# Attention layers of a graph network: transposes between the last banks, divide and ELU per bank, largest f2 from PSUM

## The edit

Between G1a, G1b and G1c, TensorE turns the first chunk of the next input ahead of the last bank's sums instead of after them. After these sums it turns the second chunk, multiplies the first, turns the third, and multiplies the second and third; before, both the first and the second were multiplied before the third was turned. VectorE divides and completes the ELU of one bank before it goes to the next; before, it divided one bank ahead.

In the head of all five scored layers the largest f2 of the last bank is read from PSUM, with one VectorE operation more, and ScalarE's copy of this bank waits for it. The exponents and their exponentials are made in two separate steps, so that the first factor can be spread before the second is there. The first probability tile is made in pieces of 384, 640 and 384 columns instead of 512, 512 and 384. Of the last chunk's value matmuls only the last tile waits for the sum of the inputs. The dummy matmuls of the head go to bank 0.

```diff
+    FIRST_PIECES = [(0, SLOTS * P), (SLOTS * P, 2 * BANK - SLOTS * P), (2 * BANK, NP - 2 * BANK)]
...
+            def turn_tiles(tiles, c):
+                for t in range(CHUNKS[c][0] // P, sum(CHUNKS[c]) // P):
+                    m = pe.transpose(ps[:, ROW_BANKS + c, (t % TPB) * P:(t % TPB + 1) * P], tiles[:, t, :], ident[:])
+                m.then_inc(rows_made, 1)
...
-                    if c == NCH - 1:
-                        pe.wait_ge(sum_made, g + 1)
                     for t in range(CHUNKS[c][0] // P, sum(CHUNKS[c]) // P):
+                        if t == NT - 1:
+                            pe.wait_ge(sum_made, g + 1)
...
                 if g:
-                    keep_clock(HEAD_KEEP, NG - 1)
-                pe.wait_ge(factors_made, a + 1)
+                    keep_clock(HEAD_KEEP, 0)
+                pe.wait_ge(bases_made, a + 1)
...
+                    if first:
+                        pe.wait_ge(prob_made, probs + min(bank + 1, NCH))
                     for t in range(t0, t0 + n):
-                        if first and t % TPB == 0:
-                            pe.wait_ge(prob_made, probs + t // TPB + 1)
...
                 for bank in range(NG):
+                    if bank == NG - 1:
+                        ahead_of_last_bank()
                     for j in range(NT - TAIL, NT):
...
-            attention(1)
             for i in range(2):
+                use = values(2 + i)
+
                 def wait_chunk(c):
 
                     tiles = sum(CHUNKS[c]) // P
                     pe.wait_ge(elu_made, NG * (i + 1) + -(-tiles // SLOTS))
-                rows_from_tiles(hp, wait_chunk, values(2 + i), used_early=2)
-                attention(2 + i)
+
+                def first_rows():
+                    wait_chunk(0)
+                    turn_tiles(hp, 0)
+
+                attention(1 + i, first_rows)
+                wait_chunk(1)
+                turn_tiles(hp, 1)
+                use(0)
+                wait_chunk(2)
+                turn_tiles(hp, 2)
+                use(1)
+                use(2)
+            attention(3)
...
                 for b, t0, n in GROUPS:
                     act.wait_ge(wh_made, NG * g + b + 1)
+                    if alpha is not None and b == NG - 1:
+                        act.wait_ge(f2_top_made, SCORED.index(g) + 1)
                     act.activation(wh[:, t0:t0 + n, 1:VW + 1], tiles_in(b, n, VW), ACT.Copy).then_inc(wh_copied, 1)
...
-                act.activation(factors[:], exponents[:], ACT.Exp, scale=1.0 - alpha).then_inc(factors_made, 1)
+                act.activation(factors[:, 0, :], exponents[:, 0, :], ACT.Exp, scale=1.0 - alpha).then_inc(bases_made, 1)
+                act.wait_ge(shifts_made, a + 1)
+                act.activation(factors[:, 1, :], exponents[:, 1, :], ACT.Exp, scale=1.0 - alpha).then_inc(ratios_made, 1)
...
-                dve.wait_ge(wh_copied, NG * (g + 1))
                 f2, minus_f1 = wh[:, :, AW], wh[:, :, AW + 1]
-                link(dve.tensor_reduce(f2_top[:], f2[:, 0:NT - 1], AX_X, ALU.max))
-                dve.tensor_tensor(f2_top[0:LAST, :], f2_top[0:LAST, :], f2[0:LAST, NT - 1:NT], ALU.max).then_inc(f2_top_made, 1)
+                dve.wait_ge(wh_copied, NG * (g + 1) - 1)
+                link(dve.tensor_reduce(f2_top[:], f2[:, 0:GROUPS[-1][1]], AX_X, ALU.max))
+                dve.wait_ge(wh_made, NG * (g + 1))
+                last_f2 = tiles_in(NG - 1, 2, VW)[:, :, D]
+                link(dve.tensor_tensor(f2_top[:], f2_top[:], last_f2[:, 0:1], ALU.max))
+                dve.tensor_tensor(f2_top[0:LAST, :], f2_top[0:LAST, :], last_f2[0:LAST, 1:2], ALU.max).then_inc(f2_top_made, 1)
                 dve.wait_ge(f2_top_turned, a + 1)
                 dve.tensor_reduce(f2_max[:], ps[:, MISC, 0:P], AX_X, ALU.max).then_inc(f2_max_made, 1)
                 dve.wait_ge(f2_max_made, a + 1)
-                dve.tensor_scalar(exponents[:, 0, :], minus_f1, f2_max[:, 0:1], 0.0, ALU.subtract, ALU.min)
+                dve.wait_ge(wh_copied, NG * (g + 1))
+                dve.tensor_scalar(exponents[:, 0, :], minus_f1, f2_max[:, 0:1], 0.0, ALU.subtract,
+                                  ALU.min).then_inc(exponents_made, 1)
                 dve.scalar_tensor_tensor(exponents[:, 1, :], f2, f2_max[:, 0:1], real[:], ALU.subtract,
-                                         ALU.mult).then_inc(exponents_made, 1)
-                dve.wait_ge(factors_made, a + 1)
-                for c, (c0, w) in enumerate(CHUNKS):
+                                         ALU.mult).then_inc(shifts_made, 1)
+                dve.wait_ge(ratios_made, a + 1)
+                for c, (c0, w) in enumerate(FIRST_PIECES):
...
                 if then is None:
-                    divide(0)
                     for b in range(NG):
-                        if b + 1 < NG:
-                            divide(b + 1)
+                        divide(b)
                         elu(b)
```

More of the change, by code:

```diff
@@ L287, in build @@
         exponents_made = sem("exponents_made")
-        factors_made = sem("factors_made")
+        bases_made = sem("bases_made")
+        shifts_made = sem("shifts_made")
+        ratios_made = sem("ratios_made")
         node_scale_made = sem("node_scale_made")
@@ L603, in turn_masks, with rows_from_tiles @@
                     m.then_inc(mask_turned, 1)
-            def rows_from_tiles(tiles, wait_chunk, use, used_early=1):
-                for c, (c0, w) in enumerate(CHUNKS):
+            def turn_tiles(tiles, c):
+                for t in range(CHUNKS[c][0] // P, sum(CHUNKS[c]) // P):
+                    m = pe.transpose(ps[:, ROW_BANKS + c, (t % TPB) * P:(t % TPB + 1) * P], tiles[:, t, :], ident[:])
+                m.then_inc(rows_made, 1)
+            def rows_from_tiles(tiles, wait_chunk, use):
+                for c in range(NCH):
                     wait_chunk(c)
-                    for t in range(c0 // P, (c0 + w) // P):
-                        m = pe.transpose(ps[:, ROW_BANKS + c, (t % TPB) * P:(t % TPB + 1) * P], tiles[:, t, :], ident[:])
-                    m.then_inc(rows_made, 1)
+                    turn_tiles(tiles, c)
                     if c == 1:
-                        for early in range(used_early):
-                            use(early)
-                for c in range(used_early, NCH):
+                        use(0)
+                for c in range(1, NCH):
                     use(c)
@@ L645, in values, with attention @@
                 return use
-            def attention(g):
+            def attention(g, ahead_of_last_bank=lambda: None):
                 name, alpha = GATS[g]
```

## The computation

```
Wh = h @ W                       # 1354 x 128
f1, f2 = Wh @ a[:128], Wh @ a[128:]
e   = leaky_relu(f1 + f2.T)      # 1354 x 1354
att = softmax(where(adj > 0, e, -big), axis=1)
return elu(att @ Wh)
```

## Baseline

| | |
|---|---|
| time, median of 3 | 600.91 us (600.41 to 601.09) |
| profiled execution: its own time, its span | 604.46 us, 602.7 us |
| TensorE matmul busy | 487.7 us (81%) |
| VectorE busy | 330.1 us (55%) |
| ScalarE busy | 185.9 us (31%) |
| share of TensorE's sums (L671) in the chain that ended last | 21% |

### One profiled run, no edit

How to read it: one execution, slowest core, us unless ns; L and a number is a source line. 1 busy time by engine, 2 the same in 40 slices (tenths; PEclk the granted TensorE clock), 3 DMA queues, 4 the chain that set the end, 5 groups by cost and what they waited for, 6 DMA issues and landing times.

```text
span 602.7 us, 9969 instructions
## 1 busy us (share of the span) xinstructions
PE 487.7 (81%) x3459; PEld 400.6 (66%) x3459; DVE 330.1 (55%) x979; ACT 185.9 (31%) x442; POOL 154.5 (26%) x252
## 2 busy tenths in 40 slices
PE   1628997999998989979979997987898548877770
PEld 1527976899887978969647775955796525544440
DVE  3825874734265848558655357057587564333333
ACT  3923016443405032050146634023502303222222
POOL 5910012000010000000110004025402037777770
PEclk9998997999989999999989998978999559899995
DMA  8920000011010000000001100067000201111004
GB/s 307 302 53 0 2 0 10 19 35 28 17 28 2 1 1 1 1 0 1 2 0 27 29 2 0 1 207 213 1 1 1 96 8 28 38 34 49 27 16 142
DMA packets 22687, 26.05 MB, mean 43 GB/s; under 512 B 5194, under 2 KB 18194, under 8 KB 22644
## 3 DMA queue, kind: packets, MB, share of 16 engines
q1 hardware_dynamic: 19124, 21.19, 10.9%
q0 software_dynamic: 3232, 4.09, 2.6%
q10 hardware_dynamic: 288, 0.20, 0.2%
HBM read 22.86 MB, written 4.56 MB: 45 GB/s over the span
## 4 chain that ended last, share of the span: by engine, by line
PE 57%; DVE 12%; DMA 9%; issue 8%; ACT 7%; POOL 6%; POOLq 0%; SPq 0%; DVEq 0%; ACTq 0%
PE ps L671 21%; PE ps L794 8%; PE ps L705 4%; DMA hp<-in_adj 3%; DMA prob<-x_rows,prob 3%; PE ps L642 3%; POOL y_rows L554 3%; PE ps L776 2%; PE ps L750 2%; PE ps L877 2%; PE ps L751 2%; PE ps L752 2%; PE ps L610 2%; DVE stats L1157 2%; PE ps L590 2%
## 5 line engine op out<-in xcount | busy, mean ns | idle before, releaser
L671 PE MATMUL ps<-wh_rest,prob 128*128 128x129 f32 x1210 | 137.9, 276 | 1.0 <-ACT wh_rest L1006 1.0
L671 PEld LDWEIGHTS ps<-wh_rest,prob 128*128 128x128 f32 x1210 | 136.5, 193 | 2.6 <-ACT wh_rest L1006 1.8
L1227 DVE SCALAR_TENSOR_TENSOR prob<-ps,factors,maskT 128x1408 f32<-128x1408 f32 x50 | 81.5, 1678 | 11.3 <-PE ps L671 11.3
L505 POOL TENSOR_SCALAR var_eps<-moments 128x4 f32<-128x4 f32 (+1 forms) x27 | 5.7, 209 | 295.6 <-DVE moments L1160 295.1
L1309 DVE SCALAR_TENSOR_TENSOR x<-ps,disp,x 128x128 f32<-128x128 f32 (+1 forms) x154 | 42.4, 342 | 55.8 <-PE ps L794 55.8
L1046 ACT ACTIVATE w_in<-ps,w_exp 128x512 f32<-128x512 f32 (+1 forms) x84 | 49.2, 635 | 44.0 <-PE ps L752 37.2
L794 PE MATMUL ps<-w_exp,w_in 128*128 128x128 f32 (+1 forms) x484 | 58.0, 280 | 0.0
L794 PEld LDWEIGHTS ps<-w_exp,w_in 128*128 128x128 f32 (+1 forms) x484 | 56.4, 192 | 0.3
L1010 ACT ACTIVATE hp_exp<-hp 128x384 f32<-128x384 f32 (+1 forms) x20 | 9.9, 497 | 141.3 <-DVE hp L1237 141.3
L549 POOL DMA_INDIRECT prob<-x_rows,prob x37 | 37.8, 1021 | 32.0 <-DVE prob L1426 21.0
L590 PE MATMUL ps<-maskT,ident_h 128*128 128x512 bf16 x184 | 44.2, 396 | 1.2 <-DVE moments L1160 1.2
(11 more groups left out here) (228 smaller groups left out, 768.0 us busy)
## 6 DMA issues: line engine op xcount, KB each, us to landing
prob<-in_adj SPq DMA_DIRECT2D x8, 677.0 KB, 9.1
w_in<-in_L_ffn_w SPq DMA_DIRECT2D x2, 2048.0 KB, 12.3
w_exp<-in_L_ffn_W SPq DMA_DIRECT2D x16, 128.0 KB, 2.1
w_exp<-in_L_ffn_expert_w SPq DMA_DIRECT2D x18, 64.0 KB, 1.9
x_rows<-xn SPq DMA_DIRECT2D x4, 256.0 KB, 2.3
hp<-in_adj SPq DMA_DIRECT2D x1, 677.0 KB
hp_exp<-in_adj SPq DMA_DIRECT2D x1, 677.0 KB, 13.3
x<-in_x SPq DMA_DIRECT2D x1, 640.0 KB
```

What stands on the lines that cost most here:

```text
L671: m = pe.matmul(ps[:, bank, (t - t0) * AW:(t - t0 + 1) * AW], prob[j % PROBS_AHEAD][:, cols(t)], wh_scaled[:, j, :], start=first and t == ...
L1227: dve.scalar_tensor_tensor(prob[j % PROBS_AHEAD][:], base_rows, factors[:, 1, j:j + 1], maskT[:, j, :], ALU.max, ALU.mult).then_inc(prob_m ...
```

## Expected

No engine is full; serial exchanges in the heads and between layers bound the kernel. Steps 1.45 us, heads 1.75 us and the later wait 0.2 us make 3.4 us, taken as 3.1 us: 597.8 us, range 596.3 to 600.2 us.

## On the chip

The kernel now needs 0.7% less time.

The changed kernel takes 596.93 us (median of ten, 594.02 to 600.13) against 601.1 us before (600.37 to 602.71); the ratio is 0.993, with an interval of 0.9909 to 0.995. The profiled execution took 595.2 us, with a span of 593.5 us.

A forecast was written before the change was run, and what follows sets the result against it.

The forecast's parts named there:

- The step between layers: Between two layers: half the value records, 0.97 us, move behind the third chunk's transposes; less 0.25 us, gains 0.72 us, twice.
- Turning the first chunk early gains little: Step between layers: ScalarE still takes four exponentials first; first copy moves from 219.90 to near 220.45, second hardly later.
- The head: Head of five scored layers: finding the largest f2 gains 0.2 us, spreading the first factor early 0.15 us; 1.75 us altogether.
- Spreading the first factor early: Head of each scored layer: spreading it without waiting for the second exponent (0.15 us) gains 0.15 us.
- Finding f2: Head: the last bank's copy, 0.4 us, leaves the path, a VectorE operation of 0.17 us enters; gains 0.2 us.
- the later wait for the sum of the inputs: Last chunk's value matmuls in the head: waiting later for the sum adds perhaps 0.1 us of gain in two layers.
- The smaller first piece gives nothing: First probability tile: its smaller first piece should gain nothing, as the second probability tile then holds TensorE.
- The sum: Whole kernel: all terms give 3.4 us; with some lost in handing over, 3.1 us is taken, to 597.8 us.
- The forecast rival: Late exponentials hold the first copy 0.55 us in both steps, five heads lose 0.2 us each: 603.0 us; chance of slower 0.06.

## Afterwards

### Why the prediction was right

The main cause of the 4.2 us (601.1 to 596.93 us, ratio 0.993) is the shorter serial path in front of the layers that compute scores, and in four of them it is measured free of the timing's spread. From VectorE's first division by the sums in G1a to that in G1b the trace went from 38.05 to 36.83 us, the same in the next layer, and the heads of G1a and of G3 (the scored layer of the fourth block), from VectorE's sum of the inputs to the first division, lost 0.48 and 0.47 us. Together that is 2 x 1.22 + 0.48 + 0.47 = 3.39 us. The distances came out the same within about 0.01 us in second traces of both programs.

**G0**, the scored layer of the first block, adds 1.07 us, for which the forecast had no term beyond 0.35 us for its head. From the turning of f2 to the first division it took 26.13 to 26.14 us in all three traces with the old head and 25.07 us in all four with the new one. Of this about 0.14 us is the earlier spreading of the first factor, by the second trace of the kernel before (2.12 to 1.98 us from f2 turned to the first probabilities); the rest goes with TensorE's granted clock, which was 0.50 (1.2 GHz, the lower of two levels) for 3.4 us there with the old head and 1.00 with the new one. That the head and the clock go together is seen in these seven traces (old head: the kernel before twice and the reordering alone; new head: the changed kernel twice, its head with the old step, and with the transposes back behind the last bank). Ahead of the spreading TensorE paused twice, for 0.88 and 1.04 us in the kernel before and for 0.72 and 0.90 us in the changed one; what in the head decides it stays open. What the finding of f2 gained in G0 can't be told beside the changing rate of the value matmuls.

**The step between layers** was forecast to gain 0.72 us: 0.97 us from multiplying the second chunk only after the third is turned, less 0.25 us for a later first copy. It gained 0.74 us (10.74 to 10.00 us from the first division to the sum of the inputs). With this reordering alone in the kernel before, a one-argument edit, the step gained 1.04 us; so the rest of the new step costs about 0.3 us, about 0.14 us with the ELU per bank and 0.16 us with the early turning.

**Turning the first chunk early gains little** was right, and too mild: it costs. With these transposes put back behind the last bank the layer took 36.66 us instead of 36.83 us. The forecast put the first copy 0.55 us later, as the transposes delay the last bank's sums, and with them its division and the exponential that ScalarE takes before it copies any row. The delay was 0.47 us, near the forecast in part by luck, since only 0.17 us of it is the transposes. The kernel before divided one bank ahead, and started this copy 6.61 us after the first division (219.90 - 213.29), as did two variants that keep this order, one with the reordering and one with the new heads (6.62 us); with the ELU per bank it was 6.91 us, with the turning ahead 7.08 us. The 0.30 us of the ELU per bank had no term in the forecast.

**The head** was forecast to gain 0.35 us, in two layers 0.45 us; it gained 0.47 us in each of the four layers G1a, G1b, G1c and G3. Spreading the first factor early gave 0.15 us, as forecast (2.13 to 1.98 us from f2 turned to the first probabilities). Finding f2 gave 0.32 us (2.08 to 1.76 us) where 0.2 us was forecast for the last bank's copy less the added operation. What was sized too small is the later wait for the sum of the inputs: it was put at 0.1 us in two layers, and the third bank's copy starts 0.19 us earlier in all four (0.61 instead of 0.80 us after the sum). With the new heads and the old step between layers the layer took 37.58 us, 0.47 us less than before. By the trace a still earlier first factor would gain next to nothing as the kernel stands: after the change the chain runs through four dummy matmuls, which in the head of G1b end at 219.71 us, just ahead of the spreading at 219.74 us.

**The smaller first piece gives nothing** was right: from the first probabilities to the first division every one of G1a, G1b, G1c and G3 takes 23.09 us in both kernels.

**The sum** was 3.4 us, of which 0.3 us were taken off for losses in handing over. No such loss was seen: for the four layers without G0 the terms add up to 3.05 us (1.45 + 4 x 0.35 + 0.2), and 3.39 us came. With the 1.07 us of G0 the distances give 4.46 us, and 601.1 - 4.46 = 596.64 us, where 597.8 us was forecast and 596.93 us measured.

**How far the time bears this out.** The measured 4.2 us agree with 4.46 us within the uncertainty of the ratio (0.9909 to 0.995, 3.0 to 5.5 us), but they can't confirm it to tenths, since stretches without a change move by more. The changed kernel and the one with the late transposes run the same instructions up to the end of G0's value matmuls, and these took 2.69 us in one and 4.92 us in the other. The forecast rival, late exponentials that nothing recovers and heads that lose 0.2 us, is seen in its first half alone: the copy is 0.47 us late, the reordering, 1.04 us alone, pays it back, and the heads gained.

### What to carry to other kernels

Between dependent layers, look first for work that stands in an engine's queue ahead of what the next engine waits for: moving eight value records behind three transposes gave 1.04 us, and needed no new overlap. Starting work earlier is worth nothing, and can cost, while a later consumer is held in its own queue: here a chunk turned 2.4 us ahead of its copy made that copy 0.17 us later. The traces suggest a better mix, which was not run: the old step with the reordering alone (9.70 us) and the new head (26.83 us from the sum to the first division) would make a layer of about 36.5 us, an estimate, against 36.83 us. Where the time of one program moves by several microseconds between executions, distances between two fixed instructions in the trace settle tenths of a microsecond that the timing can't. Such a distance has to be read with the granted clock beside it: in G0 a head that is some tenths shorter went with 1.07 us.

### What the runs showed of the hardware

The times of variants moved more than their work: the reordering alone came out 4.7 us below the kernel before where its distances give 2.1 us (1.04 us in each of two layers). One untouched stretch, from G2's sum to G3's, shows where. These are the windows of it in the kernel before and in that variant (us, busy time of PE, PEld, DVE, ACT and POOL, granted clock, DMA share, GB/s):

```profile
369.16:427.09 57.93, 49.77 (x501) 39.70 (x499) 29.48 (x106) 14.02 (x36) 19.44 (x46) 0.88 0.36 109
```

```profile
365.58:420.63 55.05, 46.34 (x499) 36.70 (x499) 29.29 (x107) 13.92 (x36) 19.13 (x46) 0.94 0.38 115
```

With a granted clock of 0.94 instead of 0.88 the same work is 2.88 us shorter, two thirds of the measured change. It took 58.15 us (0.88) in the second trace of the kernel before, and 56.42 and 56.50 us (0.91) in the two of the changed kernel. Which of the two levels, 1.2 or 2.4 GHz, holds in a part of it differs between programs whose code there is the same. Why is left open.

The granted clock of a window can mislead at the start of a trace. During G0's value matmuls of the kernel before the window gives 1.00:

```profile
48.10:52.40 4.30, 4.27 (x22) 4.10 (x22) 0.00 (x0) 1.41 (x3) 0.00 (x0) 1.00 0.00 0
```

and yet these 22 records took 4.27 us, against 2.69 us in the changed kernel. The trace's clock record of the kernel before begins only with a rise at 51.38 us, and the window counts what lies ahead of it as full. The matmuls tell the two levels apart: they follow each other every 0.22 us up to there and every 0.11 us behind it. In the changed kernel the record begins at 42.64 us, ahead of these matmuls, and with the first chunk turned late at 49.22 us, near their end, which accounts for 2.69 and 4.92 us. So ahead of the first clock record a slow stretch is recognised by the duration of equal matmuls alone. The Trainium skill, page "TensorE: Matmul & The Clock Gate", section "Seeing it yourself", warns that on trn2 the recorded clock events have been observed to be unreliable. G0 in these traces does not show that: from the first record on the pace of its matmuls changes where the record says, as in the 2.49 us above.

TensorE had waited for the last adjacency block ahead of the mask transposes that precede these matmuls: 7.68 and 7.05 us idle in the two traces of the changed kernel, where the matmuls then ran in 2.69 us, and 7.48 us with the first chunk turned late, where they took 4.92 us. The length of that wait alone does not decide when the clock rises.
